# First attention: the probabilities are transposed by VectorE in 32x32 blocks, and the blocks travel by SBUF transfers

## The chip, the cores and the metric

One core of a Trainium2 chip runs the whole network as one program. The metric is the device time of one execution, in microseconds (us). The kernel before takes 4587.63 us, the median of three runs (4587.03 to 4588.22).

## The reference

The network runs over 8 batches of 256 rows by 256 columns: a cross-attention, a feed-forward block, a second cross-attention and a second feed-forward block. The change touches the first cross-attention alone. For each batch it computes, with 16 query heads of width 128 in 4 groups that share keys and values, over 1601 context rows:

```python
q = (hidden_states @ Wq + bq).reshape(b, s, NH, HD).transpose(0, 2, 1, 3)
k = (encoder_hidden_states @ Wk + bk).reshape(b, se, NKV, HD).transpose(0, 2, 1, 3)
v = (encoder_hidden_states @ Wv + bv).reshape(b, se, NKV, HD).transpose(0, 2, 1, 3)
...
q = _rmsnorm(q, qn_w)
k = _rmsnorm(k, kn_w)
scores = jnp.einsum('bhsd,bhed->bhse', q, k) * scale
scores = scores + attention_mask[:, None, :, :]
probs = jax.nn.softmax(scores.astype(jnp.float32), axis=-1).astype(q.dtype)
```

The probabilities times the values, times Wo, are added to x. Before all this x is layer-normed, and the result of the attention is x1, which the first feed-forward block reads.

## The kernel before, in words

A tile is 128 query rows of one head against all keys, padded to 13 blocks of 128 (1664). A batch has 32 tiles: 4 groups of 4 heads of 2 tiles. Most products are split: each operand is held as a rounded high part and a low part, and `split_mm` (L360) adds three products (high by high, low by high, high by low).

`first_plan` (L80) writes one list of steps for a batch; slot t is the time around tile t. Every engine but SyncE and GpSimd walks that list and executes the steps that are its own, in that order, so an engine that waits holds all that is behind it. SyncE and GpSimd have orders of their own, by group. The list runs inside a loop over seven batches, with a prologue (the first group of batch 0) and a last batch outside.

The steps of a tile. `scores` (L410): TensorE multiplies queries and keys into four PSUM banks of 402 columns. `max` (L599): VectorE adds the mask, writes `prob` to SBUF and takes row maxima, two instructions; `neg` (L617) negates. `exp` (L500): ScalarE exponentiates `prob` in place and sums it. `turn` (L425): TensorE transposes the 13 blocks of 128x128 by the identity into three rotating PSUM banks, in four key groups (4, 3, 3 and 3 blocks); ScalarE rounds each group to `pt_hi` (L493), VectorE subtracts to `pt_lo` (L594). `pv` (L431): for each head, 39 products of 256 columns into one PSUM bank. `row` and `norm` (L442, L628) bring in the reciprocal sums; `wo` (L448) is the output projection after four heads.

Work for the next group stands in the slots beside: `kv` and `qp` (key, value and query projections), `kstat` and `qstat` (sums of squares that GpSimd multiplied out, reduced by VectorE), the norm by GpSimd's power and multiplication (L331 to L350), `kt` and `qt` (keys and queries transposed by TensorE, rounded by ScalarE, subtracted by VectorE), `vh` and GpSimd's subtraction for the values. Once a batch, `ln`, `xt` and `ctx` prepare the next batch's rows and context. Weights come from HBM on SyncE's queue, waited for by counts.

Of the kernel before, what the change touches and what calls it, by code (L numbers as in the profile page):

```python
# [11 lines left out]
P = 128  # L12
# [10 lines left out]
NEG = -1.0e30  # L23
KGROUPS = [range(0, 4), range(4, 7), range(7, 10), range(10, 13)]
# [54 lines left out]

def first_plan():  # L80

    tiles, per = G0 * HPG0 * QT, HPG0 * QT
    slots = [[] for _ in range(tiles + 2)]
    for g in range(G0):
        nxt, to = divmod(g + 1, G0)
        at = g * per
        kv = [("kv", to, i, nxt) for i in range(7)]  # L90
        qp = [("qp", to, i, nxt) for i in range(QT)]
        slots[at + 1 if g == 0 else at - 1] += qp + [("qstat", to, 0, nxt)]
        slots[at + 1] += kv[:3]
        slots[at + 3] += kv[3:] + [("kstat", to, 0, nxt), ("vh", to, 0, nxt)]
        slots[at + 5] += [("qt", to, i, nxt) for i in range(QT)] + [("kt", to, i, nxt) for i in range(4)]
        slots[at + per + 1].insert(0, ("wo", g, 0, 0))
    slots[tiles - per - 2] += [("ln", 0, 0, 1), ("xt", 0, 0, 1)]
    slots[tiles - per - 1].insert(0, ("ctx", 0, 0, 1))
    slots[tiles - per] += [("ctx", 0, 1, 1)]


    first = {tiles - 2: 0, tiles: 1, tiles + 1: 2}
    steps = []
    for t in range(tiles + 2):
        pair = t // 2 - 1
        early, late = [], slots[t]
        if t < tiles:

            early = [w for w in late if w[0] in ("wo", "kv", "qp", "qt", "kt")][:7]
            late = [w for w in late if w not in early]  # L110
        if t % 2 == 0 and pair >= 0:
            steps.append(("rinv", pair, 0, 0))
        if t + 1 < tiles:
            steps.append(("exp", t + 1, 0, 0))
        if t + 2 < tiles:
            steps.append(("max", t + 2, 0, 0))
        elif tiles - 1 <= t <= tiles:
            steps.append(("max", t - tiles + 1, 0, 1))
        if t == tiles:
            steps.append(("exp", 0, 0, 1))  # L120
        if t % 2 == 0 and pair >= 0:
            steps += [("pv", pair, j, 0) for j in range(4)] + [("row", pair, 0, 0)]
        steps += early
        scores = []
        if t + 3 < tiles:
            scores = [("scores", t + 3, j, 0) for j in range(2)]
        elif t in first:
            scores = [("scores", first[t], j, 1) for j in range(2)]
        if t < tiles:
            steps += [("turn", t, j, 0) for j in range(3)] + scores[:1] + [("turn", t, 3, 0)] + scores[1:]  # L130
        else:
            steps += scores
        if t % 2 == 0 and pair >= 0:
            steps += [("norm", pair, 0, 0)]
        steps += late
    return with_negated(steps)


def first_attention(nc, x, out, ctxT, mask, wq, wkv, wo, bias, qn, kn):

    steps = first_plan()
    TURN_BANKS, PROBS = 3, 3
    ring = Ring(steps, ("xt", "kv", "qp", "kt", "qt", "turn", "row", "wo"), TURN_BANKS)
    highs = Ring(steps, ("kt", "qt", "turn"), 1)
    TILES, PAIRS = G0 * HPG0 * QT, G0 * HPG0
    assert wq.shape[0] == G0
    C = 1

    with ExitStack() as ctx:
# [5 lines left out]
        def sem(name):  # L155
# [6 lines left out]
        wkv_raw = sb("wkv_raw", [P, KC, 2 * HD0])  # L162
# [17 lines left out]
        rows = sb("rows", [P, S])  # L180
# [6 lines left out]
        inv = sb("inv", [P, 2, 2])  # L187
        kvar, krstd = sb("kvar", [P, KT]), sb("krstd", [P, KT])
# [5 lines left out]
        ps_o = ctx.enter_context(nc.psum_tensor("a0_ps_o", [P, BANK], F32))  # L194
# [3 lines left out]
         high_ok, pv_done, taken, inv_ok, k_square, k_sum, k_var, k_rstd, k_norm, q_square, q_sum, q_var,  # L198
# [36 lines left out]
        def groups(part):  # L235

            return [(g, 0) for g in range(1, G0) if part] + [(0, 1)] * (part < 2)
# [1882 lines left out]
```

## Time and profile before

| | |
|---|---|
| median of 3 runs | 4587.63 us |
| profiled execution | 4589.03 us |
| its span, first to last instruction | 4587.3 us |
| mean granted TensorE clock | 0.948 of full speed |
| busy share TensorE, VectorE, ScalarE, GpSimd | 87%, 68%, 53%, 25% |
| mean traffic of the DMA queues | 42 GB/s |

The profile is of one execution. A line such as L596 is a line of the kernel before. "Idle before" is an engine's idle time just ahead of an instruction, with the engine or transfer that ended it; "issue" means that nothing in the profile explains it. The first attention fills the span up to 2502 us.

### The profile page before, as it was taken

The page shows a single profiled execution, that of the slowest core. Times are in us where ns is not written, and L with a number is a line of the kernel's source. Part 1 is how long each engine was busy: PE and PEld are TensorE (multiplying, and loading weights), DVE is VectorE, ACT ScalarE, POOL GpSimd, SP SyncE. Part 2 cuts the span into 40 slices and gives each one's busy share as a digit, 9 for nine tenths or more (in the row PEclk, how much of TensorE's full clock was granted, in tenths as well). Part 3 has the DMA queues.
Part 4 walks back from the last instruction along what each step waited for, and adds up shares of the span by engine and source line. Part 5 has one row for each costly group of instructions (what it writes and reads, how often), then busy time and mean ns, then how long its engine had stood idle before and what let it go on. Part 6 is the DMA issues. An engine that isn't in the chain of part 4 may idle for free. (4 is left out here: it accounts for less than half of the span.)

```text
span 4587.3 us, 87001 instructions
## 1 busy us (share of the span) xinstructions
PE 4007.7 (87%) x28044; PEld 3635.3 (79%) x28044; DVE 3136.7 (68%) x6434; ACT 2422.0 (53%) x4307; POOL 1142.2 (25%) x858
## 2 busy tenths in 40 slices
PE   6998989989989889899997769999989999974885
PEld 5887879888879888888896658888878878864885
DVE  5665656656656656566665868878878878874773
ACT  3443444435444434454444217777778768853563
POOL 4222313223222223132320021110110111105555
PEclk8999999999999999999999889999999999987997
DMA  1000100000101011001001010000000000024443
GB/s 68 23 31 29 44 28 26 33 30 20 38 29 33 21 36 41 26 24 38 29 21 39 18 38 20 23 4 20 23 16 9 23 23 1 4 75 181 177 180 132
DMA packets 70277, 192.07 MB, mean 42 GB/s; under 512 B 6960, under 2 KB 42544, under 8 KB 64560
## 3 DMA queue, kind: packets, MB, share of 16 engines
q1 hardware_dynamic: 66736, 177.80, 10.9%
q0 software_dynamic: 3072, 8.39, 0.6%
q8 instruction: 249, 4.08, 0.4%
q14 instruction: 220, 1.80, 0.1%
HBM read 161.53 MB, written 24.64 MB: 41 GB/s over the span
## 5 line engine op out<-in xcount | busy, mean ns | idle before, releaser
L596 DVE TENSOR_TENSOR a_pt_lo<-a_ps_t,a_pt_hi 128x384 fp32r<-128x384 f32 (+1 forms) x1024 | 572.5, 586 | 512.1 <-ACT a_pt_hi L498 510.7
L498 ACT CAST a_pt_hi<-a_ps_t 128x384 fp32r<-128x384 f32 (+1 forms) x1024 | 476.1, 511 | 829.0 <-PE a_ps_t L428 818.3
L1384 DVE TENSOR_TENSOR a_pt_lo<-a_ps_t,a_pt_hi 128x384 fp32r<-128x384 f32 (+1 forms) x1024 | 572.1, 586 | 186.6 <-ACT a_pt_hi L1325 185.3
L613 DVE CUSTOM_DVE_ANT_0 a_prob<-a_ps_s,a_mask 128x804 f32<-128x804 f32 x512 | 488.3, 989 | 114.8 <-issue 69.2
L1325 ACT CAST a_pt_hi<-a_ps_t 128x384 fp32r<-128x384 f32 (+1 forms) x1024 | 470.5, 515 | 170.9 <-PE a_ps_t L1247 168.4
L1247 PE MATMUL a_ps_t<-a_ident,a_prob 128*128 128x128 f32 x3328 | 501.7, 286 | 25.0 <-DVE a_pt_lo L1384 15.6
L1402 DVE CUSTOM_DVE_ANT_0 a_prob<-a_ps_s,a_mask 128x804 f32<-128x804 f32 x512 | 486.9, 988 | 42.8 <-issue 22.3
L428 PE MATMUL a_ps_t<-a_ident,a_prob 128*128 128x128 f32 x3328 | 483.2, 278 | 25.7 <-DVE a_pt_lo L596 18.7
L1247 PEld LDWEIGHTS a_ps_t<-a_ident,a_prob 128*128 128x128 f32 x3328 | 379.5, 145 | 126.1 <-DVE a_pt_lo L1384 88.9
L363 PE MATMUL a_ps_o<-a_pt_hi,a_v_hi 128*128 128x256 f32 x1664 | 473.8, 285 | 0.0
L365 PE MATMUL a_ps_o<-a_pt_lo,a_v_hi 128*128 128x256 f32 x1664 | 472.4, 284 | 0.0
L364 PE MATMUL a_ps_o<-a_pt_hi,a_v_lo 128*128 128x256 f32 x1664 | 472.0, 284 | 0.0
L428 PEld LDWEIGHTS a_ps_t<-a_ident,a_prob 128*128 128x128 f32 x3328 | 384.7, 142 | 95.4 <-DVE a_pt_lo L596 26.6
L363 PE MATMUL a_ps_s<-a_k_hi,a_q_hi 128*128 128x402 f32 x1024 | 402.2, 393 | 59.0 <-DVE a_top L613 56.4
L1333 ACT ACTIVATE a_prob<-a_prob,a_negmax 128x1608 f32<-128x1608 f32 x256 | 420.4, 1642 | 44.7 <-DVE a_negmax L1408 30.3
L502 ACT ACTIVATE a_prob<-a_prob,a_negmax 128x1608 f32<-128x1608 f32 x256 | 420.2, 1641 | 30.3 <-DVE a_negmax L619 30.3
L1259 PE MATMUL a_ps_o<-a_pt_hi,a_vv 128*128 128x256 f32 x1664 | 423.6, 293 | 0.0
L1260 PE MATMUL a_ps_o<-a_pt_lo,a_vv 128*128 128x256 f32 x1664 | 401.1, 279 | 0.0
L365 PE MATMUL a_ps_s<-a_k_lo,a_q_hi 128*128 128x402 f32 x1024 | 361.4, 353 | 0.0
L364 PE MATMUL a_ps_s<-a_k_hi,a_q_lo 128*128 128x402 f32 x1024 | 358.9, 351 | 0.0
L1259 PEld LDWEIGHTS a_ps_o<-a_pt_hi,a_vv 128*128 128x128 f32 x1664 | 313.6, 188 | 6.1
L363 PEld LDWEIGHTS a_ps_o<-a_pt_hi,a_v_hi 128*128 128x128 f32 x1664 | 317.1, 191 | 0.0
(284 smaller groups left out, 9103.9 us busy)
## 6 DMA issues: line engine op xcount, KB each, us to landing
f_w_raw<-in_w SPq DMA_DIRECT2D x23, 1536.0 KB, 6.6
f_w_raw<-in_w SPq DMA_DIRECT2D x23, 768.0 KB, 8.0
a_wq_g<-in_wq SPq DMA_DIRECT2D x32, 512.0 KB, 3.6
a_wo_g<-in_wo SPq DMA_DIRECT2D x32, 512.0 KB, 3.4
a_kv_raw<-in_ctxT SPq DMA_DIRECT2D x8, 1664.0 KB, 8.1
a_ctx<-in_ctxT SPq DMA_DIRECT2D x8, 1664.0 KB, 7.3
a_bias_g<-in_bias SPq DMA_DIRECT2D x32, 384.0 KB, 4.3
a_wkv_raw<-in_wkv SPq DMA_DIRECT2D x32, 256.0 KB, 3.5
```

Source lines behind the costliest of these rows:

```text
L363: nc.tensor.matmul(to, lh, rh, start=first, stop=False)
L364: nc.tensor.matmul(to, ll, rh, start=False, stop=False)
L365: return nc.tensor.matmul(to, lh, rl, start=False, stop=last)
L428: mm = nc.tensor.transpose(ps[:, i * P:(i + 1) * P], prob[n % PROBS][:, k * P:(k + 1) * P], ident[:, :])
L498: nc.scalar.copy(pt_hi[:, k0:k0 + w, q * P:(q + 1) * P], ps[:, 0:w * P].rearrange("p (k s) -> p k s", k=w)).then_inc(high_ok, 1)
L596: nc.vector.tensor_tensor(pt_lo[:, k0:k0 + w, q], ps[:, 0:w * P].rearrange("p (k s) -> p k s", k=w), f(pt_hi[:, k0:k0 + w, q]), ALU.subtra ...
L613: nc.vector.tensor_tensor_reduce(prob[n % PROBS][:, k].rearrange("p (c k) -> p c k", c=2), ps_s[:, 2 * c:2 * c + 2, 0:CW], maskt[:, n % QT ...
L1247: mm = nc.tensor.transpose(ps[:, i * P:(i + 1) * P], prob[n % PROBS][:, k * P:(k + 1) * P], ident[:, :])
L1259: nc.tensor.matmul(ps_o[:, 0:S], v, pt_hi[n % 2][:, k, :], start=k == 0, stop=False)
L1325: nc.scalar.copy(pt_hi[head % 2][:, k0:k0 + w, q * P:(q + 1) * P], ps[:, 0:w * P].rearrange("p (k s) -> p k s", k=w)).then_inc(high_ok, 1)
L1384: nc.vector.tensor_tensor(pt_lo[head % 2][:, k0:k0 + w, q * P:(q + 1) * P], ps_t[:, bank, 0:w * P].rearrange("p (k s) -> p k s", k=w), f(p ...
L1402: nc.vector.tensor_tensor_reduce(prob[n % PROBS][:, k].rearrange("p (c k) -> p c k", c=2), ps_s[:, 2 * c:2 * c + 2, 0:CW], maskt[:, k].rea ...
```

## The change

The transposition leaves TensorE. After the exponential, VectorE transposes every 32x32 block of the tile in place, one instruction over 128x1664. When both tiles of a head are done, SyncE issues 16 transfers from `prob` to `pt_lo`, one for each pair of partition quarters: quarter a of the query rows and quarter c of the columns go to partitions of quarter c. So that a quarter of the columns is one run of 416, keys are kept in the order (quarter, block, 32), and the mask is loaded in that order. ScalarE then rounds a whole head's key group from SBUF to `pt_hi`; the subtraction in place in `pt_lo` is GpSimd's for key groups 0 and 1 and VectorE's for 2 and 3. The value product of a head runs two heads later, half in each slot.

With it: two PSUM banks rotate instead of three, and two hold value products; the score chunks have 416 columns; queries have one buffer; VectorE's `bn_stats` replace GpSimd's squares; GpSimd and SyncE now walk the common list; SyncE first copies the key and value weights inside HBM, and later loads read that copy.

The new list, its core:

```diff
+    slots = [[] for _ in range(tiles + 5)]
...
+        slots[at + 1 if g == 0 else at - 1] += qp + [("qstat", to, 0, nxt), ("qn", to, 0, nxt)]
         slots[at + 1] += kv[:3]
+        slots[at + 3] += kv[3:] + [("kstat", to, 0, nxt)]
+        slots[at + 4] += [("kn", to, 0, nxt), ("vh", to, 0, nxt), ("vlo", to, 0, nxt)]
         slots[at + 5] += [("qt", to, i, nxt) for i in range(QT)] + [("kt", to, i, nxt) for i in range(4)]
+        slots[at + per + 4].insert(0, ("wo", g, 0, 0))
+        slots[at + per].append(("load_wo", g, 0, 0))
+        ahead = (28, 30, 30, 1) if g == 0 else (at - 4, at - 3, at - 2, nxt)
+        for kind, slot in zip(("load_wkv", "load_wq", "wkv"), ahead):
+            slots[slot].append((kind, to, 0, ahead[3]))
+    slots[tiles - 2 * per].append(("load_x", 0, 0, 1))
+    slots[tiles - per - 2] += [("load_ctx", 0, 0, 1), ("ln", 0, 0, 1), ("lnr", 0, 0, 1), ("xt", 0, 0, 1)]
+    slots[tiles - per] += [("ctx", 0, 0, 1), ("ctx", 0, 1, 1)]
+    for t in range(tiles + 5):
+        head, odd = t // 2, t % 2
         early, late = [], slots[t]
         if t < tiles:
+            early = [w for w in late if w[0] in ("wo", "kv", "qp", "kt")]
             late = [w for w in late if w not in early]
+        pv = head - 2
+        if not odd and 0 <= head - 1 < tiles // 2:
+            steps.append(("rinv", head - 1, 0, 0))
+        if odd and 0 <= head - 1 < tiles // 2:
+            steps += [("high", head - 1, j, 0) for j in (2, 3)]
+        if t < tiles:
+            steps.append(("turn", t, 0, 0))
+            if odd:
+                steps.append(("move", head, 0, 0))
+        if t + 1 < tiles or t == tiles:
+            ahead = (t + 1, 0, 0) if t + 1 < tiles else (0, 0, 1)
+            steps += [(kind, ahead[0], 0, ahead[2]) for kind in ("max", "neg", "exp")]
+        if not odd and 0 <= head - 1 < tiles // 2:
+            steps += [("high", head - 1, j, 0) for j in (0, 1)] + [("low", head - 1, j, 0) for j in (0, 1)]
+        if 0 <= pv < tiles // 2:
+            if not odd:
+                steps += [("low", pv, j, 0) for j in (2, 3)]
+            steps += [("pv", pv, 2 * odd + j, 0) for j in range(2)]
+            if odd:
+                steps.append(("row", pv, 0, 0))
+        steps += early
         if t + 2 < tiles:
+            steps += [("scores", t + 2, j, 0) for j in range(2)]
+        elif t in (tiles - 1, tiles + 1):
+            steps += [("scores", (t - tiles + 1) // 2, j, 1) for j in range(2)]
+        if odd and 0 <= pv < tiles // 2:
+            steps.append(("norm", pv, 0, 0))
         steps += late
```

The new steps on SyncE, ScalarE, VectorE and GpSimd:

```diff
+            def blocks_of(head, i):
+                to = f(pt_lo[i][:, :, :, :]).rearrange("p (q a) k j -> p q a (k j)", a=P // SQ)
+                for a in range(P // SQ):
+                    for c in range(P // SQ):
+                        sp.dma_start(to[c * SQ:(c + 1) * SQ, :, a, :],
+                                     prob[i][a * SQ:(a + 1) * SQ, :, c * CW0:(c + 1) * CW0]).then_inc(moved[i], 16)
...
+                    if kind == "move":
+                        sp.wait_ge(pv_done, (b * PAIRS + n - SIDES) * 4 + 4 + CP)
...
+                        sp.wait_ge(turned, b * TILES + QT * n + QT)
...
+                        blocks_of(n, n % SIDES)
...
+                    elif kind == "high":
+                        k = slice(KGROUPS[j][0], KGROUPS[j][-1] + 1)
+                        act.wait_ge(pv_done, (b * PAIRS + n - 1) * 4 + j + 1 + CP)
+                        if j == 0:
+                            all_moved(act, b, n)
+                        nc.scalar.copy(pt_hi[:, :, k, :].rearrange("p u k j -> p u (k j)"),
+                                       f(pt_lo[n % SIDES][:, :, k, :]).rearrange("p u k j -> p u (k j)")).then_inc(pt_high, 1)
...
+                    elif kind == "turn":
+                        dve.wait_ge(exp_ok, b * TILES + n + 1)
+                        own = prob[n // QT % SIDES][:, n % QT, :]
+                        nc.vector.transpose(own, own).then_inc(turned, 1)
+                    elif kind == "low" and j >= 2:
+                        k = slice(KGROUPS[j][0], KGROUPS[j][-1] + 1)
+                        dve.wait_ge(pt_high, (b * PAIRS + n) * 4 + j + 1)
...
+                        nc.vector.tensor_tensor(lo, f(lo), f(hi), ALU.subtract).then_inc(pt_low_dve, 1)
...
+                    elif kind == "low" and j < 2:
+                        k = slice(KGROUPS[j][0], KGROUPS[j][-1] + 1)
+                        pool.wait_ge(pt_high, (b * PAIRS + g) * 4 + j + 1)
...
+                        nc.gpsimd.tensor_tensor(lo, f(lo), f(hi), ALU.subtract).then_inc(pt_low_pool, 1)
```

The mask is loaded for each half of the query rows and each quarter of the columns, 12 runs of 32 numbers a row, and one key left over:

```diff
+                            for i in range(P // SQ):
+                                sp.dma_start(to[:, i, 0:whole, :], by_block[:, i]).then_inc(mask_in, 16)
```

## Rows read from the trace of the kernel before

**Rows 1.** Windows of four head groups and the last batch: start:end, length, busy us (xcount), clock.
```profile
147.40:219.10 71.70, 69.13 (x489) 64.06 (x488) 47.80 (x100) 34.33 (x59) 20.28 (x9) 1.00 0.07 25
219.10:298.90 79.80, 72.51 (x493) 65.41 (x492) 53.94 (x110) 37.29 (x61) 20.96 (x10) 0.96 0.14 47
298.90:368.20 69.30, 64.58 (x461) 60.78 (x460) 40.74 (x86) 30.94 (x53) 12.07 (x4) 0.98 0.03 9
368.20:458.20 90.00, 78.33 (x518) 70.97 (x517) 56.03 (x116) 37.78 (x65) 28.50 (x14) 0.94 0.11 36
2230.60:2502.00 271.40, 255.50 (x1801) 236.10 (x1799) 174.41 (x371) 128.15 (x224) 60.82 (x27) 1.00 0.07 23
```

**Rows 2.** TensorE in time: start us, length us, what it ran, [idle before <-releaser].
```profile
2474.41 1.25 PE L428 MATMUL a_ps_t<-a_ident,a_prob 128*128 128x128 f32 x10
2475.42 0.43 PE L363 MATMUL a_ps_s<-a_k_hi,a_q_hi 128*128 128x402 f32 x1
...
2476.61 0.49 PE L428 MATMUL a_ps_t<-a_ident,a_prob 128*128 128x128 f32 x3
...
998.82 0.54 PE L364 MATMUL a_ps_s<-a_k_hi,a_q_lo 128*128 128x402 f32 x1
999.15 0.54 PE L365 MATMUL a_ps_s<-a_k_lo,a_q_hi 128*128 128x402 f32 x1
```

**Rows 3.** VectorE in time at the loop's back edge.
```profile
987.18 0.69 DVE L645 TENSOR_TENSOR a_x_out<-a_ps_t,a_x_out 128x512 f32<-128x512 f32 x1 [4.34 <-PE a_ps_t L453]
997.26 1.00 DVE L613 CUSTOM_DVE_ANT_0 a_prob<-a_ps_s,a_mask 128x804 f32<-128x804 f32 x1 [9.39 <-issue]
```

**Rows 4.** VectorE, then ScalarE, in time in a plain tile.
```profile
2448.96 0.99 DVE L613 CUSTOM_DVE_ANT_0 a_prob<-a_ps_s,a_mask 128x804 f32<-128x804 f32 x1
...
2449.87 0.99 DVE L613 CUSTOM_DVE_ANT_0 a_prob<-a_ps_s,a_mask 128x804 f32<-128x804 f32 x1
...
2448.02 1.64 ACT L502 ACTIVATE a_prob<-a_prob,a_negmax 128x1608 f32<-128x1608 f32 x1
```

**Rows 5.** Groups by line, 60 to 2230 us: count, busy us, mean ns, idle before.
```profile
L349 POOL TENSOR_TENSOR a_v_lo<-a_kv_raw,a_v_hi 128x1664 fp32r<-128x1664 f32 x28 | 105.0, 3749 | 0.0
...
L346 POOL TENSOR_TENSOR a_kv_raw<-a_kv_raw,a_krstd 128x1664 f32<-128x1664 f32 x28 | 83.2, 2972 | 2.2
...
L344 POOL TENSOR_TENSOR a_krstd<-a_kvar,a_half 128x13 f32<-128x13 f32 x28 | 68.1, 2431 | 62.0 <-DVE a_kvar L571 62.0
...
L331 POOL TENSOR_TENSOR a_square<-a_q_raw 128x1024 f32<-128x1024 f32 x28 | 53.0, 1894 | 381.4 <-DVE a_q_raw L564 381.4
...
L545 DVE TENSOR_TENSOR a_ctx_lo<-a_kv_raw,a_ctx_hi 128x1664 fp32r<-128x1664 f32 x14 | 26.5, 1893 | 10.6 <-ACT a_ctx_hi L469 10.6
...
L469 ACT CAST a_ctx_hi<-a_kv_raw 128x1664 fp32r<-128x1664 f32 x14 | 22.2, 1584 | 0.0
...
L530 DVE BATCH_NORM_STATS2 a_ln<-a_x_in 128x6 f32<-128x256 f32 x14 | 5.8, 417 | 0.0
```

**Rows 6.** SyncE's first issues in time, queue totals, issues with KB and us to landing.
```profile
2.25 0.43 SPq L267 DMA_DIRECT2D a_wq_g<-in_wq  x1
2.72 0.43 SPq L268 DMA_DIRECT2D a_bias_g<-in_bias  x1
...
q1 hardware_dynamic: 66736, 177.80, 10.9%
...
a_kv_raw<-in_ctxT SPq DMA_DIRECT2D x8, 1664.0 KB, 8.1
...
x<-a_x_out SPq DMA_DIRECT2D x16, 256.0 KB, 2.9
```

**Rows 7.** VectorE in time: the first maximum of the program.
```profile
60.39 1.00 DVE L613 CUSTOM_DVE_ANT_0 a_prob<-a_ps_s,a_mask 128x804 f32<-128x804 f32 x1 [2.90 <-PE a_ps_s L365]
```

**Rows 8.** GpSimd, then VectorE, in time while the first context is split.
```profile
22.66 3.47 POOL L331 TENSOR_TENSOR a_square<-a_q_raw 128x1024 f32<-128x1024 f32 x1 [10.04 <-DVE a_q_raw L564]
...
22.49 1.88 DVE L545 TENSOR_TENSOR a_ctx_lo<-a_kv_raw,a_ctx_hi 128x1664 fp32r<-128x1664 f32 x1
```

More of the change, by code:

```diff
@@ L23 @@
 NEG = -1.0e30
+SQ = 32
 KGROUPS = [range(0, 4), range(4, 7), range(7, 10), range(10, 13)]
@@ L77, in with_negated @@
     return out
+CW0 = KT * SQ
+MOVES = 16 * (P // SQ) ** 2
 def first_plan():
     tiles, per = G0 * HPG0 * QT, HPG0 * QT
-    slots = [[] for _ in range(tiles + 2)]
+    slots = [[] for _ in range(tiles + 5)]
     for g in range(G0):
@@ L123, in first_plan @@
[L123 to L134, printed above, removed]
+        pv = head - 2
@@ L135, in first_plan, with first_attention @@
+        if odd and 0 <= pv < tiles // 2:
+            steps.append(("norm", pv, 0, 0))
         steps += late
-    return with_negated(steps)
-def first_attention(nc, x, out, ctxT, mask, wq, wkv, wo, bias, qn, kn):
+    return steps + [("store", 0, 0, 0)]
+def first_attention(nc, x, out, ctxT, mask, wq, wkv, wkv_own, wo, bias, qn, kn):
     steps = first_plan()
-    TURN_BANKS, PROBS = 3, 3
-    ring = Ring(steps, ("xt", "kv", "qp", "kt", "qt", "turn", "row", "wo"), TURN_BANKS)
-    highs = Ring(steps, ("kt", "qt", "turn"), 1)
+    TURN_BANKS, SIDES = 2, 2
+    ring = Ring(steps, ("xt", "kv", "qp", "kt", "qt", "row", "wo"), TURN_BANKS)
+    highs = Ring(steps, ("kt", "qt"), 1)
@@ L233, in batches, with all_moved, blocks, ordered @@
             body(2, B - 1, [s for s in steps if not s[-1]])
-        def groups(part):
-            return [(g, 0) for g in range(1, G0) if part] + [(0, 1)] * (part < 2)
+        def all_moved(eng, nb, head):
+            eng.wait_ge(moved[head % SIDES], MOVES * (nb * (PAIRS // SIDES) + head // SIDES + 1) + CM)
+        def blocks(ps, w):
+            return ps[:, 0:w * P].rearrange("p (k b j) -> p k b j", k=w, j=SQ)
+        def ordered(t):
+            return t.rearrange("p (b k j) -> p k b j", b=P // SQ, k=KT)
         block = ctx.enter_context(nc.Block())
@@ new lines, in batch @@
+                    with nc.allow_non_contiguous_dma("one key is left over"):
+                        for q in range(QT):
+                            rows_q = mask[q * P:(q + 1) * P]
+                            to = maskt[:, q, :].rearrange("p (b k j) -> p b k j", b=P // SQ, k=KT)
+                            by_block = rows_q[:, 0:whole * P].rearrange("p (k b j) -> p b k j", b=P // SQ, j=SQ)
+                            for i in range(P // SQ):
+                                sp.dma_start(to[:, i, 0:whole, :], by_block[:, i]).then_inc(mask_in, 16)
+                                w = min(SQ, rest - i * SQ)
+                                if w > 0:
+                                    at = whole * P + i * SQ
+                                    sp.dma_start(to[:, i, whole, 0:w], rows_q[:, at:at + w]).then_inc(mask_in, 16)
@@ L506, in batch @@
                         ps = is_full(act, part, b, step)
[L507 to L508 removed]
+                        if n % HPG0 == 0:
+                            if n:
+                                is_full(act, part, b, ("wo", n // HPG0 - 1, 0, 0))
+                            else:
+                                all_full(act, part, b)
+                        nc.scalar.copy(heads[:, n % HPG0, :], ps[:, 0:S]).then_inc(bank_free[ring.bank(part, step)], 1)
             batches(act, batch)
```

351 lines of the change are left out of this document (167 added, 184 removed).

## The prediction

> **What bounds the kernel now.** I read the page's busy shares and slices first: TensorE 87% of the span, VectorE 68%, and the first attention is the stretch up to the last store of x at 2502 us. Then the stages by windows [rows 1]: an undisturbed head group (eight tiles) takes 71.7 us, of which TensorE is busy 69.1 and VectorE 47.8; the group with the next batch's layer norm and context takes 79.8; the two groups around the loop's back edge take 69.3 and 90.0. Then TensorE in time [rows 2]: ten transposes take 1.01 us, the other three of a tile some 0.25, and the six products of half a tile's scores 1.19. So TensorE bounds the groups, and at the back edge something else does: VectorE sits 9.39 us with nothing to wait for but issue [rows 3], and TensorE after it starts score products 330 ns apart against 1.19/6 = 198 elsewhere [rows 2], which is 1.2 GHz against 2.4 GHz. The kernel before spends 8 x 1.26 = 10.1 us of a group's 71.7 on the transposes that go.
>
> **The change, part by part.** The terms come from the profiled execution (4589.03 us, span 4587.3, so 1.7 lies around the span; 1.4 above the median of the three runs).
>
> TensorE loses 1.26 us a tile and gains 14 columns in each of 12 score products (12 x 14/402 x 198 ns = 0.08): 9.4 us a group. That counts only where TensorE still ends last, so I walked one group on the new order, slot by slot (a slot is one tile).
>
> VectorE's new chain of a plain slot: turn, two maxima, negation, then the exponential on ScalarE, which the next slot's turn waits for. Maxima start 0.91 us apart [rows 4], with 832 for 804 columns 1.9 for two; negation 0.1; exponential 1.64 [rows 4], with 1664 for 1608 columns and the read of its sum 1.8. The turn isn't in the trace. The nearest row is VectorE's own pass over 128x1664, 1.88 to 1.89 us; the ends are ScalarE's cast of that size, 1.58, and GpSimd's, 3.75 [rows 5]. I take 1.88, or 1.85 start to start. The sum with two handovers is 5.8 us. TensorE's part of a plain slot (half the value product 2.3, scores 2.3) and VectorE's subtraction of two key groups in even slots (2 x 768 columns, 0.9 each at the 1.13 ns of the 1.88 us pass below, beside the exponential) lie inside it.
>
> Moving a head: 16 transfers, issued 0.47 us apart [rows 6], so the last goes out after 7.05; landing like the 256 KB store, 2.9, gives 9.9 us. The ends are 7.05 (landed when issued) and 15.2 (landing like the 1664 KB load, 8.1). In plain slots 9.9 just fits between the turn and ScalarE's rounding copies one slot later; at 15.2 it costs some 2 us a group and 5 at each batch end, 106 us in all. The weights' loads queue behind these 16 issues on SP; they have a slot or more to spare.
>
> The Trainium skill, "SBUF — State Buffer", section "Door 1: The DMA port swizzle", gives 189 GB/s for a transfer over 32 partitions against 328 over 128. By that, as an estimate, a head's 1.70 MB takes 9.0 us instead of 7.05 and the sum rises by 8 x 2 = 16 us; no run here shows such a transfer yet.
>
> Slots with group work (VectorE's time from turn to turn):
> - Slots 0, 2, 6: 3 x 5.8 = 17.4.
> - Slot 1: three key and value projections on TensorE (36 products of 256 columns, 0.12 each at the scores' rate of 198 ns for 402) set VectorE's last eviction at 7.5; then the head's scaling of 256 columns, 0.35 (a VectorE row of that width is 0.42 long): 7.9.
> - Slot 3: the last eviction ends at 8.2, scaling 0.35, then 13 statistics of 128 columns in place of one reduction of 1.88. From 417 ns for 256 columns [rows 5] I take 0.22 each (ends 0.15 and 0.42), 2.85, and 0.6 for the small steps: 11.9.
> - Slots 4 and 5, the dearest. The new GpSimd order puts the head's two subtractions ahead of the key norm. ScalarE can round only after the exponential (5.8), its copy of 1024 columns takes 1.0 at the rate of its 1.58 us cast; GpSimd's subtractions of 1024 and 768 columns at the 2.25 ns of its 3.75 us row [rows 5] take 2.3 and 1.73 (at its multiplication's rate 1.9 and 1.4); then power 2.43 and scaling 2.97 [rows 5]: with handovers the keys are ready 16.6 us after slot 4 began. TensorE asks for them at 8.8. Behind its wait stand this slot's scores; behind VectorE's wait the scaling and the query turn. Four key turns over two banks take TensorE 2.95, since each bank passes ScalarE and VectorE before it is free; scores 2.3; two query turns through both engines 2.5: 24.4 for both slots, where some 16.6 would do.
> - Slot 7: query projections, scaling, eight statistics: 9.3.
> Sum 17.4 + 7.9 + 11.9 + 24.4 + 9.3 = 70.9, against 71.7: TensorE's 9.4 us turn into VectorE's chain and the wait for keys.
>
> The layer norm slot grows by 10.5 us, since its GpSimd power (0.73) now stands behind two subtractions and the weights' split (2.8); the context slot grows by 8: 18.5 against 79.8 - 71.7 = 8.1 before, +10.4 a batch.
>
> The batch's end. From slot 31 on: turn and buffer 2.5, transfers 9.9, rounding 1.0, GpSimd 2.3 + 1.75, products 1.1 + 2.2, scaling with the reciprocal's row 0.7, and output projection with its addition 4.3 + 0.7 [rows 3]: 26.4 with handovers. Then the loop's 9.4 as before, and 4.5 for a query projection that moves into slot 1, less the 9.3 of slot 7 already counted: 31.0. Before it was 69.3 + 90.0 - 2 x 71.7 = 15.9. So +15.1.
>
> A looping batch: 4 x (-0.8) + 10.4 + 15.1 = +22.3; seven make +156. The last batch, 271.4 before [rows 1], becomes 3 x 70.9 + 4.5 + 41.2 (seven slots without projections) + 26.4 = 284.8: +13. The start: the mask comes in 12,288 pieces of 128 B, needed by the first maximum at 60.4 [rows 7]. At the hardware queue's mean packet (10.9% of 16 engines' 4587.3 us over 66736 packets [rows 6] = 0.12 us, 768 to an engine) 92 us from about 12: up to +44; landed with the other first loads, nothing. I take +15: VectorE and TensorE have their own first 60 us to fill, so only the excess counts. Removed squares and the odd extra load are off the path. Sum +184: 4589.0 + 184 = 4773, or 4772 from the median.
>
> Not in the sum: TensorE's idle 7.8 us at the keys. After 9.5 idle its clock fell [rows 2]; falling in each group would cost some 2 us, 64 in all.
>
> **The rivals.**
> A, the other side: faster. The keys are ready when TensorE asks, because GpSimd reaches them early. Slots 4 and 5 then take 16.6 and the group 63.1; over 31 groups -242: about 4530. It decides at 8.8 us after slot 4's start. For it: GpSimd is busy 20.3 of 71.7 us now [rows 1]. Against it: the written order, subtractions first. If VectorE's chain shrinks too, TensorE's 9.4 a group is the most that can come back: 4589 - 32 x 9.4 + 8 x 15 + 15 = 4423.
> B, slower: the turn costs the 3.75 of the dear end. +1.9 in the four places a group where VectorE's chain rules, 32 groups: +243, about 5016. Nothing in the trace speaks against it but the nearness of VectorE's other passes.
> C, slower: VectorE's subtraction and GpSimd's block one another. Rows show it: GpSimd's square of 128x1024 took 3.47 us while VectorE split the context, against a mean of 1.89 [rows 5, 8], 1.6 more. In my walk the two meet only in the context slot; if they meet at every head, with up to 2.3 us each, 128 x 2.3 = +294: 5067. The Trainium skill's "SBUF — State Buffer", section "Who interferes with whom", states it as a full block between a VectorE instruction with two SBUF inputs and a GpSimd one that reads SBUF; the trace agrees (3.47 for 1.89).
> D: errors cancel and nothing is measured, 4588.
>
> **How the numbers follow.** Forecast 4772, chance 0.50, own range 4690 to 4870 (cheap turn -38, cheap transfers -23 and dear ones +106, mask -15 to +29, clock +64; not all at once). A 0.28, B 0.10, C 0.07, D 0.05. Range 4500 to 4990: it leaves out the best of A and most of B and C. A change within 0.2% (9 us) can't be told from none. Faster is A, 0.28; same is D, 0.05; slower the rest, 0.67.
>
> **What would show it.** Right: VectorE's turn near 1.9 us; groups near 71 us with TensorE idle some 8 us before the key transposes, GpSimd's key scaling named as releaser; 31 us for the back edge's surplus; transfers complete some 10 us after the second turn. Wrong: key transposes without that wait (A), turn rows above 2.5 us (B), GpSimd subtractions well above 2.3 us beside VectorE's (C), or a first maximum past 100 us.

## The result and the profile after

The changed kernel takes 5099.95 us (5092.28 to 5101.68) against 4587.33 before (four runs each): ratio 1.1112, interval 1.1095 to 1.1130. The direction was forecast, the size was not: +513 us instead of +184, outside the range. The profiled execution has a span of 5097.4 us. From its page: busy time per engine, and the granted clock in 40 slices (tenths of full speed).

```profile
PE 3877.4 (76%) x24716; PEld 3513.5 (69%) x24716; DVE 3447.5 (68%) x7010; ACT 2378.1 (47%) x3795; POOL 1527.4 (30%) x1047
PEclk8887888978878888888888878899999999996998
```

TensorE fell from 87% to 76%, and VectorE's share stayed: no engine took over as the bound, the waits grew. The stores of x say where. A looping batch takes 372.0 us (310.4 before), the last 319.5 (271.4), the start 10 us more, and the first attention ends at 2991.5 instead of 2502.0; the other 20 us lie in code that was not touched. Windows of a looping batch, of one of its undisturbed groups, and of slots 4 and 5 of the group before it, to be held against [rows 1]:

```profile
811.83:1183.80 371.97, 267.60 (x1536) 245.45 (x1536) 237.47 (x483) 134.94 (x174) 130.30 (x61) 0.84 0.38 99
895.41:979.90 84.49, 65.65 (x385) 60.77 (x384) 56.91 (x119) 32.97 (x43) 32.02 (x15) 0.86 0.40 100
850.61:878.01 27.40, 16.54 (x88) 15.12 (x87) 14.94 (x33) 11.92 (x16) 13.20 (x5) 0.75 0.45 120
```

Each row ends with the granted clock, the DMA share and GB/s. The group takes 84.5 us where 70.9 were forecast; its clock is 0.86, and 0.75 in slots 4 and 5. The operations themselves cost what they should (lines over five batches; busy us, mean ns, then the idle time before them and who ended it):

```profile
L658 DVE STREAM_TRANSPOSE a_prob<-a_prob 128x1664 f32<-128x1664 f32 x160 | 304.9, 1905 | 37.0 <-ACT a_prob L548 18.4 <-issue 16.4
L398 POOL TENSOR_TENSOR a_pt_lo<-a_pt_lo,a_pt_hi 128x1024 fp32r<-128x1024 f32 (+1 forms) x160 | 342.0, 2159 | 933.9 <-ACT a_pt_hi L543 933.9
L411 PE MATMUL a_ps_t<-a_wkv_hi,a_ctx_hi 128*128 128x256 f32 x520 | 168.4, 324 | 110.0 <-ACT a_heads L557 73.4 <-DVE a_ctx_lo L595 33.4 <-DVE a_kv_raw L608 3.1
L444 PE MATMUL a_ps_t<-a_wq_g,a_xT 128*128 128x512 f32 x160 | 80.4, 631 | 11.3 <-ACT a_heads L557 11.3
L450 PE MATMUL a_ps_t<-a_ident,a_kv_raw 128*128 128x128 f32 x260 | 68.3, 432 | 182.2 <-POOL a_kv_raw L387 154.5 <-DVE a_k_lo L646 27.7
L699 DVE TENSOR_TENSOR a_heads<-a_ps_o,a_heads 128x256 f32<-128x256 f32 x80 | 33.3, 417 | 76.4 <-ACT a_heads L557 76.4
```

The turn takes 1.905 us, 1.88 was taken. The forecast wait for the scaled keys is there: 154.5 us in 20 groups, 7.7 each against 7.8. What the forecast does not have is ScalarE's copy to a_heads (L557) as a releaser of TensorE's projections. VectorE's and ScalarE's rows of slot 1 and TensorE's row after them show the place (start, duration):

```profile
902.81 0.38 PE L487 MATMUL a_ps_t<-a_ident,a_inv 128*128 128x128 f32 x2
905.23 1.68 ACT L548 ACTIVATE a_prob<-a_prob,a_negmax 128x1664 f32<-128x1664 f32 x1 [0.90 <-DVE a_negmax L682]
906.91 0.35 ACT L557 COPY a_heads<-a_ps_t 128x256 f32<-128x256 f32 x1
907.32 0.39 PE L411 MATMUL a_ps_t<-a_wkv_hi,a_ctx_hi 128*128 128x256 f32 x1 [2.70 <-ACT a_heads L557]
908.97 0.42 PE L413 MATMUL a_ps_t<-a_wkv_lo,a_ctx_hi 128*128 128x256 f32 x1
909.43 0.69 DVE L608 TENSOR_TENSOR a_kv_raw<-a_ps_t,a_bias_g 128x512 f32<-128x512 f32 x1 [3.42 <-PE a_ps_t L413]
```

The row of reciprocals is written at 902.8 into one of two rotating banks and holds it until ScalarE's copy, which stands in ScalarE's order behind the next tile's exponential: 4 us in which the projections have one bank. TensorE sits 2.7 us, runs 1.1 us at 0.12 us from product to product, and then falls to half its clock until 911.7 (0.21 us a product, granted clock 0.50 from 909.5 to 911.0).

In the kernel before the row goes through a rotating bank too, and there too the next tile's exponential stands ahead of its copy. But the maxima for that exponential are taken one slot earlier, so it is done in time and ScalarE stands waiting for the row. First these waits from 60 to 2230 us (total, times, longest), then one row and its copy:

```profile
ACT a_rows L508 <- PE a_ps_t L445: 380.0, 112, 4.1
2474.19 0.38 PE L445 MATMUL a_ps_t<-a_ident,a_inv 128*128 128x128 f32 x2
2474.61 0.37 ACT L508 COPY a_rows<-a_ps_t 128x256 f32<-128x256 f32 x1 [3.87 <-PE a_ps_t L445]
```

From the start of the row to the end of its copy it is 0.79 to 0.86 us before and 3.9 us after (median over all heads). After, the exponential waits for maxima of its own slot (the [0.90 <-DVE a_negmax] above).

A slot's length is the difference between two starts of the turn. Summed over the four groups of one looping batch, in us; the last five columns are experiments below:

| slots | forecast | after | row aside | keys first | both | both, keys late | row, keys late |
|---|---|---|---|---|---|---|---|
| 1 | 36.1 | 46.6 | 36.1 | 46.6 | 36.7 | 37.7 | 36.4 |
| 3 | 47.6 | 55.2 | 46.7 | 55.2 | 46.5 | 46.5 | 46.5 |
| 4 and 5 | 97.6 | 111.9 | 112.1 | 93.1 | 95.8 | 83.2 | 89.7 |
| 7 (three) | 27.9 | 34.8 | 31.6 | 34.7 | 31.8 | 27.9 | 27.7 |

Of the rest, layer norm slot 17.05 (forecast 16.3), context slot 14.25 (13.8), end of the batch 34.2 (35.8), plain slots 5.8 (5.8).

### The profile page after: what moved, and what is told of

It is laid out like the page before. It is cut to its first block and busy times, and to the rows that moved or that the text cites. A ratio compares the mean times of both kernels' runs of the same rounds, so it can differ in the third digit from the quotient of the medians.

```text
span 5097.4 us, 80776 instructions
## 1 busy us (share of the span) xinstructions
PE 3877.4 (76%) x24716; PEld 3513.5 (69%) x24716; DVE 3447.5 (68%) x7010; ACT 2378.1 (47%) x3795; POOL 1527.4 (30%) x1047
## 5 line engine op out<-in xcount | busy, mean ns | idle before, releaser
L548 ACT ACTIVATE a_prob<-a_prob,a_negmax 128x1664 f32<-128x1664 f32 x256 | 431.2, 1684 | 1290.9 <-DVE a_negmax L682 1290.9
L398 POOL TENSOR_TENSOR a_pt_lo<-a_pt_lo,a_pt_hi 128x1024 fp32r<-128x1024 f32 (+1 forms) x256 | 545.8, 2154 | 1478.5 <-ACT a_pt_hi L543 1478.5
L1447 DVE TENSOR_TENSOR a_pt_lo<-a_ps_t,a_pt_hi 128x384 fp32r<-128x384 f32 (+1 forms) x1024 | 572.2, 586 | 187.2 <-ACT a_pt_hi L1388 186.1
L411 PE MATMUL a_ps_s<-a_k_hi,a_q_hi 128*128 128x416 f32 x1024 | 443.1, 433 | 195.3 <-DVE a_top L675 193.5
L1388 ACT CAST a_pt_hi<-a_ps_t 128x384 fp32r<-128x384 f32 (+1 forms) x1024 | 469.7, 515 | 187.9 <-PE a_ps_t L1310 185.3
L1465 DVE CUSTOM_DVE_ANT_0 a_prob<-a_ps_s,a_mask 128x804 f32<-128x804 f32 x512 | 487.3, 988 | 61.3 <-issue 31.8
L658 DVE STREAM_TRANSPOSE a_prob<-a_prob 128x1664 f32<-128x1664 f32 x256 | 487.6, 1905 | 55.7 <-ACT a_prob L548 31.3
L1310 PE MATMUL a_ps_t<-a_ident,a_prob 128*128 128x128 f32 x3328 | 500.9, 286 | 25.6 <-DVE a_pt_lo L1447 15.4
L675 DVE CUSTOM_DVE_ANT_0 a_prob<-a_ps_s,a_mask 128x832 f32<-128x832 f32 x512 | 496.9, 1003 | 11.0 <-PE a_ps_s L413 8.8
L543 ACT CAST a_pt_hi<-a_pt_lo 128x768 fp32r<-128x768 f32 (+1 forms) x512 | 425.2, 881 | 163.0 <-PE a_ps_o L413 104.9
```

The costliest lines, as they stand in the source:

```text
L398: nc.gpsimd.tensor_tensor(lo, f(lo), f(hi), ALU.subtract).then_inc(pt_low_pool, 1)
L411: nc.tensor.matmul(to, lh, rh, start=first, stop=False)
L543: nc.scalar.copy(pt_hi[:, :, k, :].rearrange("p u k j -> p u (k j)"), f(pt_lo[n % SIDES][:, :, k, :]).rearrange("p u k j -> p u (k j)")).t ...
L548: nc.scalar.activation(own, own, ACT.Exp, bias=negmax[:, n % 4:n % 4 + 1], scale=1.0, accum_out=total[:, n % 4:n % 4 + 1]).then_inc(exp_ok, 1)
L658: nc.vector.transpose(own, own).then_inc(turned, 1)
L675: nc.vector.tensor_tensor_reduce(prob[head % SIDES][:, q, k].rearrange("p (c k) -> p c k", c=2), ps_s[:, 2 * c:2 * c + 2, 0:CW0], maskt[:, ...
```

## The experiments

**Row aside.**
```
-    ring = Ring(steps, ("xt", "kv", "qp", "kt", "qt", "row", "wo"), TURN_BANKS)
+    ring = Ring(steps, ("xt", "kv", "qp", "kt", "qt", "wo"), TURN_BANKS)
...
-    mm = nc.tensor.transpose(ps[:, q * P:(q + 1) * P],
+    mm = nc.tensor.transpose(ps_o[:, n % SIDES, S + q * P:S + (q + 1) * P],
```


> One edit to the changed kernel (5100 us): the transposed row of reciprocals goes to the unused half of the value products' PSUM bank instead of one of the two rotating banks, with two semaphores of its own. Theory R (rows block a bank): in 20 steady groups the matrix products of keys, values and queries waited 73.4 + 11.3 us for ScalarE's copy of that row, 4.2 us a group; VectorE's scaling waited 76.4 for it, partly the same time. 32 groups give back 4.2 to 7 us each: 4875 to 4965 us, and the waits for that copy on TensorE go to nothing. Theory K (the wait for the keys alone makes the loss) expects the time to stay above 5060.

Measured 4927.95 us: -172, inside the range of theory R; 161 of it lie in the first attention, 10 in the code behind it (table below). The two lines of before, over five batches of this run:

```profile
L413 PE MATMUL a_ps_t<-a_wkv_hi,a_ctx_hi 128*128 128x256 f32 x520 | 159.0, 306 | 34.3 <-DVE a_ctx_lo L597 33.5 <-DVE a_q_raw L616 0.5
L446 PE MATMUL a_ps_t<-a_wq_g,a_xT 128*128 128x512 f32 x160 | 73.0, 599 | 0.0
```

The copy is gone as a releaser, and slots 1 and 3 fall onto the forecast (36.1 and 46.7 for 36.1 and 47.6). The cure by order, ScalarE's copy ahead of the exponential, was not tried. A third rotating bank, with both heads' value sums in one bank, was not tried: VectorE would read that bank while TensorE writes it.

**Keys first, and both.**
```
-        slots[at + 3] += kv[3:] + [("kstat", to, 0, nxt)]
-        slots[at + 4] += [("kn", to, 0, nxt), ("vh", to, 0, nxt), ("vlo", to, 0, nxt)]
+        slots[at + 3] += kv[3:] + [("kstat", to, 0, nxt), ("kn", to, 0, nxt)]
+        slots[at + 4] += [("vh", to, 0, nxt), ("vlo", to, 0, nxt)]
```


> One edit to the changed kernel: GpSimd's power and scaling of the keys come one slot earlier in its order, ahead of the head's two subtractions. Theory K: TensorE's 154.5 us of waiting for the scaled keys in 20 groups, 7.7 a group, goes: 5100 - 32 x 7.7 = 4855 us. Theory R (the rotating bank is what matters, and the keys are asked for by an engine that is late anyway) expects less than 60 us of gain.

> Both edits together. If R and K are separate losses in separate slots they add up: 5100 - 32 x (7.7 + 4.2 to 7) = 4630 to 4720 us. If one covers the other the time is that of the better one alone. Below 4587 us (the kernel before) neither expects it, since the layer norm slot (+11 us a batch), the context slot (+8) and the batch's end (+15) remain.

Measured 4970.14 us for the keys alone, -130 where theory K expected -245, and 4791.88 for both: -308 against -172 - 130 = -302, so the two losses add up as expected, but the second is half as large. The run with both shows why. A part is slot 4, which grows by 1.4 us a group: GpSimd's key scaling now runs (846.58 to 849.56) beside VectorE's two subtractions. After, then in the run with both:

```profile
854.54 1.83 DVE L664 TENSOR_TENSOR a_pt_lo<-a_pt_lo,a_pt_hi 128x768 fp32r<-128x768 f32 x2
```
```profile
847.95 3.29 DVE L666 TENSOR_TENSOR a_pt_lo<-a_pt_lo,a_pt_hi 128x768 fp32r<-128x768 f32 x2
```

The rest is slot 5. Slots 4 and 5 of one group, TensorE, ScalarE and VectorE in time (start, duration), then TensorE's longest wait there:

```profile
852.88 0.93 PE L452 MATMUL a_ps_t<-a_ident,a_kv_raw 128*128 128x128 f32 x7
855.75 1.68 ACT L550 ACTIVATE a_prob<-a_prob,a_negmax 128x1664 f32<-128x1664 f32 x1 [1.31 <-DVE a_negmax L684]
857.68 1.16 ACT L532 ACTIVATE a_k_hi<-a_ps_t,a_kn_s 128x512 fp32r<-128x512 f32 x2
858.40 1.90 DVE L648 SCALAR_TENSOR_TENSOR a_k_lo<-a_ps_t,a_kn_s,a_k_hi 128x128 fp32r<-128x128 f32 x7 [2.69 <-ACT a_k_hi L532]
861.41 0.55 PE L414 MATMUL a_ps_s<-a_k_hi,a_q_lo 128*128 128x416 f32 x1
861.75 0.55 PE L415 MATMUL a_ps_s<-a_k_lo,a_q_hi 128*128 128x416 f32 x1
```
```profile
PE a_ps_t L452 <- DVE a_k_lo L648: 5.8, 1, 5.8
```

TensorE begins to turn the keys 4.8 us before ScalarE gets to them: its pass stands behind the exponential, as the row's copy did. TensorE then sits 5.8 us on two full banks with the scores queued behind, and runs these 0.34 us apart (granted clock 0.50 from 861 to 864). One wait took the place of the other.

**Keys late.**
```
-            early = [w for w in late if w[0] in ("wo", "kv", "qp", "kt")]
+            early = [w for w in late if w[0] in ("wo", "kv", "qp")]
```


> The run with both edits (4792 us) with one word more: the key transposes no longer stand ahead of the scores in their slot but behind them. In that run they are issued at once, but ScalarE's first pass over them stands behind the exponential, which is 1.7 us long and follows the maxima; TensorE sits 5.8 us on the two banks, then runs the scores at 0.34 us a product instead of 0.19, and the slot takes 16.4 us. Theory Q (a queue behind the exponential): scores first, the chain of keys and queries then ends at about 13 us: 4792 - 32 x 3.4 = 4683 us. Rival: the chain through ScalarE and VectorE is as long wherever it stands, since both banks empty through both engines: 4780 to 4800.

Measured 4661.80 us, -130: the queue, not the chain. Slots 4 and 5 fall from 95.8 to 83.2 in a batch, slot 7 from 31.8 to 27.9.

**Row aside and keys late, GpSimd's order left as it was.** Both edits above, without the second.

> The accounts of the prediction: the changed kernel with the row of reciprocals aside and the key transposes behind the scores, but GpSimd's key scaling left behind the two subtractions, where the prediction had it and priced it. The forecast was 4772 us, the changed kernel takes 5100. If the 328 us between them are the shared bank (172 in its own run), the key chain behind the exponential (some 120 to 130) and the place of the second attention's instructions (some 20), this run, without the first two, takes 4772 + 20 = 4790 us, 4775 to 4815. If the key wait hides the exponential's chain (the keys are late anyway, so it does not matter where their transposes stand), it stays near 4928, and some 140 us have another cause.

Measured 4715.84 us, 74 below the 4790 expected. So that account was not complete. The place of the transposes matters even more when the keys come late (4928 to 4716, -212, against -130 when they come early): with the scores ahead of them the wait does not hold up the scores, which the forecast's 24.4 us for these slots had priced in (89.7 for 97.6 in a batch, over eight batches 63 of the 74 us). So moving GpSimd's scaling is worth 54 us here (4716 to 4662) and 130 or 136 where the transposes stand first.

**A quarter of the bytes.**
```
-    sp.dma_start(to[c * SQ:(c + 1) * SQ, :, a, :],
-                 prob[i][a * SQ:(a + 1) * SQ, :, c * CW0:(c + 1) * CW0]).then_inc(moved[i], 16)
+    sp.dma_start(to[c * SQ:(c + 1) * SQ, :, a, 0:CW0 // 4],
+                 prob[i][a * SQ:(a + 1) * SQ, :, c * CW0:c * CW0 + CW0 // 4]).then_inc(moved[i], 16)
```


> The changed kernel with each of the 16 transfers of a head carrying the first 104 of 416 columns of its block: the same issues and waits, a quarter of the bytes; three quarters of the probabilities' columns are left out (both destination buffers are set to zero at the start, some us once). Theory D (the transfers' traffic of some 80 GB/s slows the other engines' work or makes the rounding late in every head) expects 100 us or more to come back. Theories R and K expect the steady groups as long as they were, 84 us, and only the batch's end to be shorter, by at most the 5.6 us that ScalarE waited there for the transfers: 5055 to 5105.

Measured 5100.08 us: nothing. A transfer lands 1.85 us after its issue instead of 2.19, but 16 issues take 10.2 us for 10.3, and at the batch's end ScalarE waits almost as long (5.2 us for 5.6). The transfers' bytes cost the kernel no time here; what their issues cost, the next one shows.

**Half of the issues on ScalarE.**
```
-                for a in range(P // SQ):
+                for a in range(2):
...
+                    elif kind == "move":
+                        act.wait_ge(turned, b * TILES + QT * n + QT)
...
+                        for a in range(2, P // SQ):
+                            for c in range(P // SQ):
+                                act.dma_start(to[c * SQ:(c + 1) * SQ, :, a, :],
+                                              prob[i][a * SQ:(a + 1) * SQ, :, c * CW0:(c + 1) * CW0]).then_inc(moved[i], 16)
```


> The same run (4573 us) with 8 of a head's 16 transfers issued by ScalarE behind its rounding copies instead of by SyncE. A quarter of the bytes changed nothing, so the issues (7.05 us a head) set when a head has landed. If ScalarE issues as cheaply as it can while it waits for the maxima anyway, the batch's end loses 3.5 us eight times and the rest little: 4530 to 4550 us. If each issue costs ScalarE's own time like SyncE's 0.44 us, 3.5 us a head push the exponential back by up to 1.4 us in each odd slot: up to 180 us slower, 4750.

The edit is on the run "context and norm" below (4573 us). Measured 4918.60 us, +345: the second case, and dearer. ScalarE in slot 5:

```profile
882.34 5.47 ACTq L557 DMA_DIRECT2D a_pt_lo<-a_prob  x8
887.92 1.68 ACT L562 ACTIVATE a_prob<-a_prob,a_negmax 128x1664 f32<-128x1664 f32 x1 [4.89 <-issue]
```

The maxima were negated at 884.15; the exponential starts 3.6 us later, behind eight issues of 0.62 us median. 345/128 odd slots = 2.7 us each. The batch's end did get shorter: its last slot falls from 34.9 to 33.0 us.

**Context and norm.** On "both, keys late": statistics and power for x two slots earlier, the context's load and rounding one slot earlier ("lnx" is the scaling of x alone, "clo" VectorE's part of the context).
```
-    slots[tiles - per - 2] += [("load_ctx", 0, 0, 1), ("ln", 0, 0, 1), ("lnr", 0, 0, 1), ("xt", 0, 0, 1)]
-    slots[tiles - per] += [("ctx", 0, 0, 1), ("ctx", 0, 1, 1)]
+    slots[tiles - per - 4] += [("ln", 0, 0, 1), ("lnr", 0, 0, 1)]
+    slots[tiles - per - 3].append(("load_ctx", 0, 0, 1))
+    slots[tiles - per - 2] += [("lnx", 0, 0, 1), ("xt", 0, 0, 1)]
+    slots[tiles - per - 1] += [("ctx", 0, 0, 1), ("ctx", 0, 1, 1), ("clo", 0, 0, 1)]
+    slots[tiles - per].append(("clo", 0, 1, 1))
```


> As the run before, and the batch's layer norm statistics and GpSimd's power for them two slots earlier, the context's load and rounding one slot earlier. The prediction put the layer norm slot at +10.5 us and the context slot at +8 a batch because GpSimd's and ScalarE's queues stand ahead. If that is the cause they fall from 17.0 and 14.2 us to some 8.5 each: 12 us less in each of 7 batches after what the context adds to the slot before, 85 in all, about 4600 us if the run before gives 4683. If it is the work itself (the pass over the context, the transposes of x): less than 20 us.

Measured 4573.12 us, -89 for the 85 expected; the slots fall from 17.05 and 14.25 to 7.7 and 7.5, the slot between them grows from 9.9 to 10.7, and slots 20 and 21 grow from 20.8 to 24.0. It was the queues, as the prediction had it. This version beats the kernel before: ratio 0.996, interval 0.9947 to 0.9974; 14 us of it lie in the first attention.

**Maxima ahead of the turn in even slots.**
```
-        if t < tiles:
-            steps.append(("turn", t, 0, 0))
-            if odd:
-                steps.append(("move", head, 0, 0))
+        if t < tiles and odd:
+            steps += [("turn", t, 0, 0), ("move", head, 0, 0)]
...
+        if t < tiles and not odd:
+            steps.append(("turn", t, 0, 0))
```


> As the run before, and in even slots VectorE takes the next tile's maxima before the turn of this one, so that ScalarE's exponential runs beside the turn. If VectorE's chain with its wait for the exponential bounds the plain slots (5.8 us, as the prediction has it), a pair of slots loses 0.7 to 1.4 us: 128 pairs, 90 to 180 us less, 4420 to 4510 if the run before gives 4600. If TensorE or the transfers bound the plain slots: no change, or slower by the rounding copies that then wait for the transfers.

Measured 4694.14 us, +121. VectorE's wait for the exponential was not what a faster pair lacked: the plain pair of slots 6 and 7 takes 14.8 us in both runs, slots 8 and 9 take 13.7 for 13.4. Of the 17 us that a batch loses, slots 4 and 5 of the four groups carry 12.6 and the pair with the layer norm 5.8; the other pairs together gain 1.4. ScalarE's waits over 290 us of this run, then of the run it is made from:

```profile
ACT a_pt_hi L548 <- PE a_ps_o L418: 21.6, 15, 7.3
ACT a_pt_hi L548 <- DMA a_pt_lo<-a_prob: 17.1, 6, 5.8
PE a_ps_o L416 <- DVE a_pt_lo L670: 11.6, 8, 2.6
```
```profile
ACT a_pt_hi L548 <- DMA a_pt_lo<-a_prob: 11.7, 4, 6.1
ACT a_pt_hi L548 <- PE a_ps_o L418: 3.4, 5, 1.7
PE a_ps_o L416 <- DVE a_pt_lo L670: 3.3, 2, 2.4
```

The rounding copies now wait for the products of the head before (one buffer of rounded probabilities) and for the transfers. How much each of the two costs was not told apart.

**Projections spread.** `slots[at + 2] += kv[3:5]`, and only `kv[5:]` in slot 3.

> The run that beats the kernel before (4573 us), with two of the four last key and value projections of a group moved from slot 3 to slot 2. Slot 3 takes 11.8 us there: TensorE's four projections set the last eviction at 8.2, and the 13 statistics come behind it. With two of them the last eviction ends near 5.6: slot 3 near 9.6, slot 2 near 7.1 instead of 5.8, 0.9 us a group less, 30 in all: 4545 us. If VectorE is full in both slots, no change.

Measured 4559.09 us, -14 for the 30 expected; but the first attention alone gains 24, and the code behind it, which was not touched, loses 7. In three groups of a batch slots 2 and 3 change places (7.2 and 10.5 for 5.8 and 11.8: VectorE is full in both); only the group after the loop's edge gains, 2.6 us.

**Instructions moved by 16 places.**
```
             batches(dve, batch)
+            for _ in range(16):
+                stand(dve, dve_passed)
```


> The changed kernel (5100 us) with 16 increments of a semaphore that nobody waits for on VectorE behind its last instruction of the first attention: no work is changed, but VectorE's instructions of all later stages lie 16 places further on. The second attention's code is the same before and after the change, yet its batches take 168.7 us after and 165.9 before (and 168.7, 168.8, 167.2, 166.8, 166.2 in runs with small edits to the first attention). If that comes from where its instructions lie, this run gives another length than 168.7 by 0.5 us or more; if it comes from anything else that the change leaves behind (the clock, the memory's layout), 168.6 to 168.8.

Measured 5073.09 us, -27, the second attention's batch 165.4 us instead of 168.7. One line of its waits over the same seven batches, after and then in this run:

```profile
DVE a_prob L1465 <- issue: 31.6, 15, 4.1
```
```profile
DVE a_prob L1467 <- issue: 14.5, 4, 3.9
```

So a shift of VectorE's instructions by itself is worth as much as the 20 us in untouched code. That these come from the shift of the change is likely, not shown. The second attention takes 168.7 to 168.8 us a batch in the three kernels whose VectorE executes as many instructions ahead of it as in the changed one (after, keys first, a quarter of the bytes), and 166.2 to 167.2 in the six that only have the row aside and a new order besides. What in the place decides was not found. VectorE's waits for issue in these seven batches do not tell the kernels apart: they are 10.3 us at 167.1 us a batch in "both, keys late" and 22.2 at 165.9 in the kernel before. The split of each traced run at the last store of x of the first attention, in us:

| run | first attention | behind it |
|---|---|---|
| before | 2502.0 | 2085.3 |
| after | 2991.5 | 2105.9 |
| row aside | 2830.4 | 2095.8 |
| a quarter of the bytes | 2989.3 | 2107.4 |
| after, 16 places | 2987.5 | 2084.9 |
| keys first | 2857.6 | 2108.8 |
| both | 2699.2 | 2092.6 |
| both, keys late | 2563.6 | 2096.1 |
| row, keys late | 2624.1 | 2093.5 |
| context and norm | 2487.8 | 2086.4 |
| maxima ahead | 2607.6 | 2085.6 |
| half on ScalarE | 2821.4 | 2093.5 |
| spread | 2463.7 | 2093.6 |
| spread, 16 places | 2458.5 | 2089.2 |

> The fastest version so far (4559 us, its second attention 167.1 us a batch) with the 16 idle semaphore increments on VectorE behind the first attention. In the changed kernel they took the second attention's batch from 168.7 to 165.4 us and the whole from 5100 to 5073. If the place of the instructions works by their distance from some boundary, here too the batch changes, by up to 3 us either way: 4535 to 4585. If the increments shift nothing here: 4555 to 4563.

On the spread version they give 4549.11 us (the batch 165.9 for 167.1; 5 us less in the first attention, 4 less behind it): ratio to before 0.9911, interval 0.9895 to 0.9928, the fastest version run. The last two steps (14 and 10 us) are, as totals, no larger than what a shift alone can do (27 us). Its steady group takes 67.0 us, TensorE busy 59.6 of them at a clock of 0.97:

```profile
738.77:805.81 67.04, 59.62 (x385) 54.90 (x385) 58.43 (x119) 33.15 (x43) 32.53 (x15) 0.97 0.49 125
```

## Why the prediction was wrong

The forecast of a looping batch was 332.7 us, it took 372.0. By the table the groups' slots carry 46.6 - 36.1 = 10.5, 7.6, 14.3 and 6.9 us of it, the two special slots 1.2, the end -1.6: 38.9 of 39.3. Seven batches 275, the last batch 34.7, the start -5, the code behind the first attention 20.6, which the sum had at nothing: 325 of the 328 us between 4772 and 5100.

- **Plain slots, the turn, GpSimd's and VectorE's subtractions: right.** 5.8 us; 1.905; VectorE's pass 0.96, GpSimd's 2.40 and 1.82 (medians) for 0.9, 2.3 and 1.73. Rival B falls. TensorE's gain of 9.4 us a group is right too: busy 69.1 in a group before, 59.6 in the fastest run, at a clock of 1.00 and 0.97.
- **"Slot 1 ... 7.9", "slot 3 ... 11.9", "slot 7 ... 9.3": the step that failed.** The walk has TensorE's products and VectorE's evictions in these slots, and no term for the row of reciprocals, a third user of the two banks: it put the row's hold on its bank at nothing without a reason. The row is not new; what is new is that the exponential ahead of its copy comes late, after maxima of the same slot, so that the row holds a bank 3.9 us instead of 0.86 (medians), and that only one other bank is left. Which of the two alone would have cost how much was not tried. With the row out of the ring slots 1 and 3 take the forecast's time; slot 7 falls only halfway (31.6 for 27.9) and takes it when the key transposes stand late. The row is 161 of the 328 us, and the run without it takes 172 less.
- **"Slots 4 and 5 ... 24.4": the wait right, what follows it mis-sized.** GpSimd's order was read rightly: power and scaling behind two subtractions, keys ready 16.4 us after slot 4 began (16.6 forecast). GpSimd and TensorE there:

```profile
857.40 4.19 POOL L398 TENSOR_TENSOR a_pt_lo<-a_pt_lo,a_pt_hi 128x1024 fp32r<-128x1024 f32 x2 [12.79 <-ACT a_pt_hi L543]
864.05 2.97 POOL L387 TENSOR_TENSOR a_kv_raw<-a_kv_raw,a_krstd 128x1664 f32<-128x1664 f32 x1
867.16 1.73 PE L450 MATMUL a_ps_t<-a_ident,a_kv_raw 128*128 128x128 f32 x7 [7.24 <-POOL a_kv_raw L387]
871.60 0.70 PE L411 MATMUL a_ps_s<-a_k_hi,a_q_hi 128*128 128x416 f32 x1
873.13 0.55 PE L412 MATMUL a_ps_s<-a_k_hi,a_q_lo 128*128 128x416 f32 x1
875.17 1.03 PE L455 MATMUL a_ps_t<-a_ident,a_q_raw 128*128 128x128 f32 x8
878.01 1.89 DVE L658 STREAM_TRANSPOSE a_prob<-a_prob 128x1664 f32<-128x1664 f32 x1
```

From the keys to the scores 4.4 us, not 2.95: VectorE's pass over the keys, behind ScalarE's, is 13 pieces and takes 1.90 + 1.65. The scores take 3.6, not 2.3: after 7.2 us of idleness TensorE's granted clock is 0.50 from 867.1 to 874.2, that is 1.2 GHz, and most of the products start 0.35 us apart. This is the loss left out of the sum as "some 2 us, 64 in all". Queries 2.8 for 2.5. Over the batch +14.3.
- **Rival A's condition, and its price.** With the keys in time the slots should have taken 16.6 us; with GpSimd's scaling first they took 23 to 24. The walk did not see that ScalarE's key pass stands behind the exponential, nor that the scaling would meet VectorE's subtractions. With the transposes behind the scores as well they take 20.8 in the mean.
- **The batch's end: right by luck, its errors cancel.** The 16 transfers were issued 0.64 us apart, not 0.47 [rows 6]. The first goes out 3.6 us after the turn began, not 2.5, as the products of the head two before, whose buffer it fills, are just done. The loop's edge cost VectorE 3.2 us, not 9.4 [rows 3].

```profile
1156.13 10.28 SPq L273 DMA_DIRECT2D a_pt_lo<-a_prob  x16
1168.07 3.25 ACT L543 CAST a_pt_hi<-a_pt_lo 128x1024 fp32r<-128x1024 f32 x4 [5.64 <-DMA a_pt_lo<-a_prob]
1186.76 1.91 DVE L658 STREAM_TRANSPOSE a_prob<-a_prob 128x1664 f32<-128x1664 f32 x1 [3.17 <-issue]
```

From issue to rounding 11.9 us for 9.9, from rounding to the addition's end 15.5 for 14.0: 1.1 + 2.0 + 1.5 - 6.2 = -1.6, end 34.2 for 35.8.
- **Rival C: not at each head.** VectorE's subtraction met GpSimd's in the context slot (2.72 us mean for 1.89 [rows 5]) as the walk had it, and at the batch's end (VectorE's two passes 3.05 us instead of 1.83, beside GpSimd's subtraction). Where an edit brings them together it shows: with GpSimd's key scaling first, slot 4 takes 1.4 us more in each group, as above.
- **The start: +10 for +15, by luck.** The 15 were the mask's. Its last piece landed at 62.2 us, and the first maximum, at 66.0 us instead of 60.4, waited for TensorE's scores. The mask cost nothing there; what makes up the 10 us was not taken apart.

The Trainium skill's "SBUF — State Buffer", section "Door 1: The DMA port swizzle", had given 2 us more for the last head of each batch by its rate over 32 partitions. The extra 2 us at the end are there, but not by its rule: with a quarter of the bytes the 16 issues took 10.2 for 10.3 us and ScalarE's wait was 5.2 for 5.6.

## What to carry to other kernels

When a change takes a rotating bank away or moves an instruction that empties one, list every tenant of the ring with the instruction that empties it, and what stands ahead of that instruction on its engine; an 0.35 us copy behind a 1.7 us exponential held two engines here. A wait ahead of work that does not need it costs that work too and then the clock: put the steps that may be late behind those that cannot, and only then shorten the wait. The walk by slots with durations from rows held within 0.8 us in the plain, layer norm and context slots, and in slots 1 and 3 once the row was aside; where a slot is off by more, look first for a queue that is missing, then at the clock, and only then for a dearer operation. Ahead of a claim about a gain of some 10 us, look at the stages that were not edited: here they moved by 23 us.

## What was not expected of the hardware

- 16 increments on VectorE changed unchanged code by 3.3 us in 169; between these two kernels VectorE's longest waits for issue there differ as well (31.6 against 14.5 us), which other kernels do not bear out.
- A block transfer (32 partitions, 104 KB) takes its issuing engine 0.60 us (median of 2048 on SyncE; 0.62 on ScalarE), the load behind it at the batch's end 0.44; it lands 2.2 us after issue, 1.85 with a quarter of its bytes, and the kernel's time was the same.

```profile
L273 SPq DMA_DIRECT2D a_pt_lo<-a_prob x2048: 585/601/2087, 78.9 to 2972.5; - x187
```
